# Row constants replicated in DRAM, input loads reordered, and new static orders on all five engines

## What was changed

The row constants (biases and layer norm factors, 10 rows of 256) were one copy in DRAM, which the transfer read anew for each of the 128 partitions. Now DRAM holds 128 copies and each partition reads its own; as many bytes are moved as before. SyncE issues its loads in another order: `xt`, `adj` and `x` are interleaved otherwise, and `x` and `x@1` come ahead of `w.3`, the 1 MB of layer 2's weights. All other engines have a new table with the same steps.

```diff
 ORDER = {
     "tensor": [
-        "k0 q0 k0@1 v0 q0@1 v0@1 s0 s0.1 s0@1 s0.1@1 l1w s0.2 s0.3 k0@2 q0@2 s0.2@1 v0@2 s0.3@1 s0@2 k0@3 p0",
-        "s0.1@2 q0@3 p0@1 v0@3 p0.1 p0.2 s0@3 p0.1@1 p0.2@1 s0.1@3 p0.3@1 p0.3 s0.2@2 s0.3@2 hop0 hop0@1 hop0.1",
-        "hop0.1@1 back0@1 back0 back0.1 back0.1@1 hop0.2@1 hop0.2 hop0.3 hop0.3@1 s0.2@3 s0.3@3 back0.2 back0.3",
-        "back0.2@1 p0@2 hop0.4 hop0.5 hop0.4@1 back0.4 p0.1@2 p0.2@2 back0.5 back0.3@1 p0@3 p0.3@2 hop0.6 hop0.5@1",
...
+        "k0 q0 v0 k0@1 q0@1 v0@1 s0 s0.1 s0@1 s0.1@1 k0@2 l1w s0.2 s0.3 s0.2@1 s0.3@1 q0@2 v0@2 p0 k0@3 q0@3 s0@2",
+        "s0.1@2 p0.1 p0@1 p0.2 p0.1@1 v0@3 p0.2@1 p0.3 p0.3@1 s0@3 s0.1@3 hop0@1 hop0.1@1 hop0 hop0.1 back0@1",
+        "back0.1@1 back0 back0.1 s0.2@2 s0.3@2 hop0.2 hop0.2@1 hop0.3 hop0.3@1 back0.2@1 back0.2 back0.3 s0.2@3",
+        "s0.3@3 hop0.4 hop0.5 p0@2 p0.1@2 back0.4 back0.5 p0.2@2 p0.3@2 hop0.6 hop0.7 hop0@2 hop0.1@2 hop0.4@1",
...
     ],
     "scalar": [
-        "x0 split split.1 x0@1 split.2 k0 k0@1 x0@2 x0@3 q0 q0@1 exp0 exp0.1 exp0@1 l1w exp0.1@1 k0@2 split.3 q0@2",
-        "exp0.2 exp0.3 exp0.2@1 p0 k0@3 exp0.3@1 q0@3 p0@1 exp0@2 p0.1@1 p0.1 exp0.1@2 p0.2 p0.3 p0.2@1 p0.3@1",
-        "exp0@3 hop0@1 hop0 hop0.1 hop0.1@1 exp0.1@3 exp0.2@2 hop0.2 hop0.2@1 hop0.3 hop0.3@1 exp0.3@2 p0@2 hop0.4",
...
+        "x0 split split.1 split.2 k0 x0@1 q0 x0@2 k0@1 x0@3 q0@1 exp0 exp0.1 exp0@1 exp0.1@1 k0@2 l1w exp0.2",
+        "exp0.3 q0@2 p0 exp0.2@1 exp0.3@1 k0@3 q0@3 p0.1 p0.2 p0@1 p0.1@1 exp0@2 p0.2@1 p0.3@1 p0.3 exp0.1@2",
+        "hop0@1 hop0.1@1 hop0 hop0.1 exp0@3 exp0.1@3 hop0.2@1 hop0.2 hop0.3 exp0.2@2 exp0.3@2 hop0.4 hop0.5",
...
     ],
     "gpsimd": [
-        "absent@1 absent absent@2 absent@3 e0@1 e0 e0.1 e0.2 e0.3 e0.1@1 e0.2@1 e0.3@1 e0@2 e0@3 e0.1@2 e0.2@2",
-        "e0.3@2 e0.1@3 e0.2@3 e0.3@3 pow sc pow@1 e1 pow@2 sh sc@1 sc@2 e1@1 sh@1 pow.1 sc.1 pow@3 e1@2 sc@3",
...
+        "absent absent@3 absent@2 absent@1 e0@1 e0 e0.1 e0.1@1 e0.2 e0.3 e0.2@1 e0.3@1 e0@2 e0.1@2 e0.2@2 e0.3@2",
+        "e0@3 e0.1@3 e0.2@3 e0.3@3 pow sc pow@1 sc@1 pow@2 e1 sh pow.1 e1@1 sc@2 sh@1 e1@2 sc.1 sh@2 pow@3 pow.1@1",
...
     ],
     "vector": [
-        "x0 split split.1 x0@1 split.2 v0 x0@2 x0@3 v0@1 fill0 max0 fill0.1 max0.1 fill0@1 max0@1 fill0.1@1 xv",
-        "max0.1@1 rec0 rec0.1 rec0@1 fill0.2 max0.2 fill0.3 l1w max0.3 rec0.1@1 v0@2 fill0.2@1 rec0.2 max0.2@1",
-        "cols rec0.3 fill0.3@1 fill0@2 max0.3@1 fill0.1@2 rec0.2@1 max0@2 max0.1@2 rec0.3@1 v0@3 split.3 fill0@3",
-        "max0@3 fill0.1@3 xv@3 fill0.2@2 max0.1@3 max0.2@2 fill0.3@2 rec0@2 back0@1 rec0.1@2 back0 back0.1",
...
+        "split x0 split.1 split.2 cols x0@1 v0 x0@2 x0@3 v0@1 fill0 max0 fill0.1 max0.1 fill0@1 max0@1 fill0.1@1",
+        "max0.1@1 rec0@1 xv rec0 rec0.1 fill0.2 rec0.1@1 max0.2 fill0.3 max0.3 l1w fill0.2@1 max0.2@1 fill0.3@1",
+        "rec0.2 rec0.3 max0.3@1 v0@2 rec0.2@1 rows fill0@2 fill0.1@2 max0@2 rec0.3@1 max0.1@2 v0@3 fill0@3 max0@3",
+        "fill0.1@3 xv@3 max0.1@3 back0@1 back0 back0.1 fill0.2@2 back0.1@1 max0.2@2 fill0.3@2 rec0@2 rec0.1@2",
...
     ],
     "sync": [
-        "xt xt@1 col bv adj xt@2 xt@3 adj@1 l1 adj@2 adj@3 w.3 x x@1 row x@2 x@3 w.4 adjt w.5 w.6 adjt@1 adjt@2",
+        "xt col bv adj xt@1 adj@1 xt@2 xt@3 adj@2 adj@3 l1 x x@1 w.3 row x@2 x@3 w.4 w.5 adjt w.6 adjt@1 adjt@2",
     ],
 }
@@ -299,10 +299,10 @@
                 if step == "col":
                     sp.dma_start(col[:], cols).then_inc(col_loaded, 16)
                 if step == "bv":
-                    sp.dma_start(row[:, 0:1], rows[0:1].unsqueeze(0).to_broadcast([P, 1, D])).then_inc(bv_loaded, 16)
+                    sp.dma_start(row[:, 0:1], rows[:, 0:1]).then_inc(bv_loaded, 16)
                 if step == "row":
-                    sp.dma_start(row[:, 1:], rows[1:len(ROWS)].unsqueeze(0).to_broadcast([P, len(ROWS) - 1, D])).then_inc(row_loaded, 16)
-                    sp.dma_start(row_once[:], rows[len(ROWS):].unsqueeze(0).to_broadcast([P, len(ROWS_ONCE), D]))\
+                    sp.dma_start(row[:, 1:], rows[:, 1:len(ROWS)]).then_inc(row_loaded, 16)
+                    sp.dma_start(row_once[:], rows[:, len(ROWS):])\
                         .then_inc(row_once_loaded, 16)
                 if step == "adj":
                     sp.dma_start(pairs[it].absent[:], adj[it]).then_inc(pairs[it].adj_loaded, 16)
@@ -984,7 +984,7 @@
         "weights": np.stack([chunked(w[n]) for n in LOADED], axis=1),
         "l1_weights": np.stack([chunked(a) for a in l1], axis=1),
         "cols": np.stack([vec[n].reshape(NC, P) for n in COLS]).reshape(-1, P).T,
-        "rows": np.stack([vec[n] for n in ROWS + ROWS_ONCE]),
+        "rows": np.broadcast_to(np.stack([vec[n] for n in ROWS + ROWS_ONCE]), (P, len(ROWS + ROWS_ONCE), D)),
     }
     arrays = {f"in_{k}": np.ascontiguousarray(a) for k, a in arrays.items()}
     maps = [{k: a[c * PAIRS:(c + 1) * PAIRS] if k in SPLIT_BY_PAIR else a for k, a in arrays.items()}
```

## The computation

```python
# L0: 8 heads of 32, scores masked by adj, softmax; 4 hops z = 0.9 * pros @ z + 0.1 * v
y = x + z;                x = layernorm(y) * gamma0 + beta0
# L1: one head of 256
w = softmax(mask(x @ Wq @ (x @ Wk).T / 16));  y = x + (w @ (x @ Wv)) @ Wo + bo1
x = layernorm(y) * gamma1 + beta1
# L2: 8 heads, one hop
y = x + attn(x) @ Wo + bo2;  x = layernorm(y) * gamma2 + beta2
# L3: for labels 1..4 the mean of x over the neighbours with that label, then a GRU cell
out = relu(concat(means) @ Wd.T + bd)
r = sigmoid(out @ Wri.T + bri + x @ Wrh.T + brh)
z = sigmoid(out @ Wzi.T + bzi + x @ Wzh.T + bzh)
n = tanh(out @ Wni.T + bni + r * (x @ Wnh.T + bnh))
return layernorm((1 - z) * n + z * x) * gamma3 + beta3
```

## The kernel as it stood

| what | value |
|---|---|
| time, median of 3 runs | 233.09 us (232.29 to 234.88) |
| the profiled execution | 235.02 us, span of its slowest core 233.2 us |
| spans of the cores | 228.4 to 233.2 us, mean granted clock 0.977 to 0.984 |
| busy: PE, DVE, ACT, POOL | 212.8, 185.1, 162.1, 76.7 us |
| DMA | 11.38 MB, nearly all in the first 40 us |

### Profiler output for the unedited kernel

One profiled execution on the slowest core, in us unless ns is written; L12 is line 12 of the kernel. 1 busy time (PEld: TensorE's weight loads), 2 busy tenths in 40 slices (PEclk: granted clock), 3 DMA queues, 4 the chain that ended last, 5 costly groups with the idle time before them and its releaser, 6 DMA issues.

```text
span 233.2 us, 5690 instructions; the slowest of 8 cores (228.4 to 233.2 us)
## 1 busy us (share of the span) xinstructions
PE 212.8 (91%) x2202; PEld 193.4 (83%) x2202; DVE 185.1 (79%) x443; ACT 162.1 (69%) x526; POOL 76.7 (33%) x82
## 2 busy tenths in 40 slices
PE   7899699899999989699998988999999999999960
PEld 7898688788989879589997967887888998999950
DVE  0458489998589899696999999999768656858885
ACT  2475599999998776638899998997545564263530
POOL 1023147056231573952376455536001000000111
PEclk9999999999999999958999999999999999999996
DMA  6999995000000000000000000000000000100111
GB/s 152 121 319 270 346 319 193 4 3 1 6 3 0 3 0 6 0 0 3 1 0 3 0 3 0 6 0 0 3 0 3 0 0 0 48 1 3 44 46 45
DMA packets 5354, 11.38 MB, mean 49 GB/s; under 512 B 720, under 2 KB 2896, under 8 KB 4944
## 3 DMA queue, kind: packets, MB, share of 16 engines
q1 hardware_dynamic: 4896, 10.24, 15.0%
q10 hardware_dynamic: 432, 0.79, 1.5%
HBM read 9.98 MB, written 1.05 MB: 47 GB/s over the span
## 4 chain that ended last, share of the span: by engine, by line
PE 44%; DVE 26%; ACT 11%; DMA 6%; SPq 5%; issue 3%; POOL 3%; POOLq 0%; ACTq 0%; DVEq 0%
PE bank_A L329 10%; PE bank_B L329 9%; DMA xn<-in_x 6%; ACT E L600 5%; PE bank_B L523 4%; DVE y L831 4%; PE bank_A L377 3%; PE bank_B L377 3%; DVE xT_lo L837 2%; PE bank_A L352 2%; SPq L308 2%; DVE nmax L789 2%; ACT E L606 2%; DVE stats L818 2%; PE bank_A L523 2%
## 5 line engine op out<-in xcount | busy, mean ns | idle before, releaser
L716 POOL TENSOR_TENSOR E<-E,rsum 128x512 f32<-128x512 f32 x32 | 34.4, 1085 | 40.1 <-DVE rsum L793 40.1
L600 ACT ACTIVATE E<-bank_A,nmax 128x128 f32<-128x128 f32 x64 | 23.5, 427 | 3.8 <-DVE nmax L789 3.8
L600 ACT ACTIVATE E<-bank_B,nmax 128x128 f32<-128x128 f32 x64 | 23.5, 427 | 3.2 <-DVE nmax L789 3.1
L363 PE MATMUL bank_A<-kT,qT 32*128 32x128 f32 x128 | 19.8, 293 | 3.7 <-ACT E L600 2.7
L363 PEld LDWEIGHTS bank_A<-kT,qT 32*128 32x128 f32 x128 | 16.4, 194 | 7.2 <-ACT E L600 4.1
L727 POOL TENSOR_TENSOR rstd<-var,minus_half 128x1 f32<-128x1 f32 x8 | 4.4, 557 | 49.4 <-DVE var L945 49.4
L363 PE MATMUL bank_B<-kT,qT 32*128 32x128 f32 x128 | 19.9, 294 | 0.0
L329 PE MATMUL bank_B<-xT_hi,w_hi 128*128 128x256 f32 x64 | 18.3, 306 | 1.7 <-DVE xT_lo L837 0.8
L724 POOL TENSOR_TENSOR rstd<-var,minus_half 128x2 f32<-128x2 f32 x12 | 8.8, 732 | 33.0 <-DVE var L827 33.0
L329 PE MATMUL bank_A<-xT_hi,w_hi 128*128 128x256 f32 x64 | 17.3, 293 | 0.0
L329 PE MATMUL bank_B<-xT_hi,w_lo 128*128 128x256 f32 x64 | 17.2, 289 | 0.0
(11 more groups left out here) (203 smaller groups left out, 771.3 us busy)
## 6 DMA issues: line engine op xcount, KB each, us to landing
w_in<-in_weights SPq DMA_DIRECT2D x3, 1024.0 KB, 18.8
xT<-in_xt SPq DMA_DIRECT2D x4, 256.0 KB, 9.3
l_in<-in_l_weights SPq DMA_DIRECT2D x2, 512.0 KB, 8.9
xn<-in_x SPq DMA_DIRECT2D x4, 256.0 KB, 14.6
out<-xn SPq DMA_DIRECT2D x8, 128.0 KB, 1.7
row<-in_rows SPq DMA_DIRECT2D x1, 896.0 KB, 15.6
w_in<-in_weights ACTq DMA_DIRECT2D x3, 256.0 KB, 7.4
absent<-in_adj SPq DMA_DIRECT2D x4, 128.0 KB, 10.4
```

The costliest lines, as they stand in the source:

```text
L363: mm = nc.tensor.matmul(bank[:, at:at + P], p.qT[hs, c, ns], p.kT[hs, c, ns], start=True, stop=True)
L600: a = nc.scalar.activation(p.E[:, part].rearrange("p g c n -> p (g c) n")[:, k], p.AB[part % 2][:, k * P:(k + 1) * P], ACT.Exp, bias=p.nma ...
L716: nc.gpsimd.tensor_tensor(e, e, p.rsum[:, part].unsqueeze(2).to_broadcast([P, SB, P]), ALU.mult).then_inc(mine, 1)
```

## Timing with the edit

New time over old: 0.9882, so faster.

The changed kernel took 231.08 us (median), the kernel before 233.16 us in the same comparison. The ratio is 0.9882, 95% interval 0.9834 to 0.9929: faster by 1.2%. It is estimated from all the executions compared and so is not quite the quotient of the two medians, 0.991.

What follows compares the result with a forecast made beforehand. Past 40 us TensorE was taken to bound the kernel, so gains must come from its idle time and low clock: 233.1 less 2 (start) less 1.5 (middle), about 229.6; forecast 229.7 us, 8 times in 10 within 225.5 to 234.5.

Steps and rivals of the forecast that it cites:

- The step on the replication: At 9 to 12 us, DMA engines 0.90 busy at only 102 GB/s: replicating the constants may give back 0.5 to 1 us.
- The step on the load order: At 20 to 40 us, x ahead of w.3 (3.4 us of traffic) and xv two steps back remove most of VectorE's 3.1 us wait.
- The 2 us of the start: Net gain forecast from the kernel's start, with load order, replication and the cost of v0 ahead of k0@1: about 2 us.
- The step on the middle: At 80 to 160 us, new orders may give back 1.5 us of 6.0 us idle and at most 3.6 us of low clock.
- The step on v0 ahead of k0@1: At the start, running v0 ahead of k0@1, when its weights come third, costs perhaps 1 us.
- The tail: The kernel's end, where TensorE has little left to do, keeps its last steps: no gain.
- The way to a slower end: Interleaving of pairs 1 and 2 misses its times; middle waits outgrow the start's gain by 2 us, low clock repeats: 237 us.

## Afterwards

### Why the prediction was right, and where a step of it missed

**The outcome.** 229.7 us was forecast, 231.08 us was measured, inside the range of 225.5 to 234.5. By the medians that is a gain of 2.1 us, by the ratio 2.8 us, where 3.4 were expected. That it came so near is in part luck: one term was too small, one was credited with a gain that another made, and one came out about right from only one of its two sources.

**The main cause** is in two parts, and neither gives the whole gain alone. The engines' new tables make the core of each neighbouring pair that ends first end 1.6 us sooner (229.3 to 227.7 us). The time, though, is that of the slowest core. With the constants in one small array in DRAM, one core of each neighbouring pair gets its first loads late, and it eats this gain: with the tables alone the kernel took 1.0003 of the time before. Copies for each partition free that core: with the copies alone the ratio was 0.9939, with copies and tables 0.9898, with all three parts of the change 0.9882, and with all but the copies 0.9982. The 1.0% between the last two is clear of the noise. What the tables add to the copies is not so by the ratios (0.9916 to 0.9962 against 0.9833 to 0.9963), but the first core of a pair shows it: 229.0 us with the copies alone, 227.7 with the tables too.

**The step on the replication was right in kind and too small.** The 128 copies of the constants were to give back 0.5 to 1 us. Copies alone are worth 0.6% of 233 us, 1.4 us, and taken out of the changed kernel they cost 1.0%, 2.3 us. The clue was read right: DMA engines 0.90 busy at 102 GB/s. What was missed is that this was the profile of the slowest core alone. Over 6 to 12 us its neighbour, core 0, moved 240 GB/s to its 123. The table of cores hinted at more, with spans between 228.4 and 233.2 us.

**The step on the load order fails.** The prediction took VectorE's wait of 3.1 us for xn, the input x, as a matter of the queue's order, to be cured by issuing x ahead of 1 MB of weights, and made it most of a 2 us gain at the start. The wait was on cores 1, 3, 5 and 6 only (3.1, 1.3, 0.3 and 1.7 us), those whose loads were held back. With the copies alone it was gone on all of them, and TensorE's idle time in 20 to 40 us fell from 2.49 us to 0.23 on core 1 and from 0.89 to 0.24 on core 3, with x still behind the weights. With the new load order alone the wait was gone as well, but the kernel took 237.77 us, 1.8% more: xT of pair 1 came later than the old tables wanted it (ScalarE of core 1 waited 6.6 us for xT in place of 3.0). Beside copies and tables the new order is worth 0.2% by the ratios, which the noise of half a per cent does not resolve. The 2 us of the start did come on the profiled cores, by another cause.

**The step on the middle: the size held, from one of its two sources.** 1.5 us were to come out of idle time and the low clock together. The first core of a pair gained 1.6 us, but not from idle time. In the two profiles the first cores (0, 2, 4 and 7 before, 1, 2, 4 and 6 after) have TensorE idle for 17.4 to 17.7 us of the span before and 17.9 to 18.0 after, while the same 2202 matmuls keep it busy for 211.1 to 212.8 us before and 209.2 to 209.8 after. On the profiled cores, the slowest, idle time in 80 to 160 us was 6.01 us before and 6.22 after, and TensorE's wait of nearly 2 us behind GpSimd is in both kernels, at another place. Before, core 1 (start us, length us):

```profile
94.21 2.28 DVE L752 TENSOR_TENSOR w_lo<-w_in,w_hi 128x2048 fp32r<-128x2048 f32 x1
94.31 3.33 POOL L733 TENSOR_TENSOR xn<-y,row 128x512 f32<-128x512 f32 x1 [0.48 <-DVE y L831]
...
97.61 0.68 POOL L724 TENSOR_TENSOR rstd<-var,minus_half 128x2 f32<-128x2 f32 x1
...
98.32 0.99 DVE L831 TENSOR_SCALAR y<-bank_A,mv,rstd 128x256 f32<-128x256 f32 x2 [1.83 <-POOL rstd L724]
...
99.37 0.66 PE L352 MATMUL bank_A<-ident,y 128*128 128x128 f32 x4 [1.97 <-DVE y L831]
```

After, core 7:

```profile
73.28 2.27 DVE L752 TENSOR_TENSOR w_lo<-w_in,w_hi 128x2048 fp32r<-128x2048 f32 x1
73.45 2.58 POOL L720 TENSOR_TENSOR E<-E,rsum 128x256 f32<-128x256 f32 x1 [1.74 <-DVE rsum L849]
...
76.08 0.67 PE L473 MATMUL bank_B<-ident,E 128*128 128x128 f32 x2 [1.92 <-POOL E L720]
```

Both times VectorE splits a 128x2048 block of weights in about 2.3 us, w.4 before and w.3 after, so these are two collisions of one kind and not one that was shifted. A GpSimd multiplication that starts 0.1 to 0.2 us later ends 1.15 us, respectively 0.5 us, after the split. The same multiplications take 1.3 us and 0.61 us elsewhere, so GpSimd makes next to no headway while VectorE works. Before, the factors rstd stand behind the multiplication on GpSimd, VectorE waits 1.83 us for them, and TensorE waits 1.97 us for VectorE's y; after, TensorE waits for the multiplication itself. Waits of 1.9 to 2.0 us stand there on all eight cores of both kernels. By the Trainium skill, SBUF — State Buffer, section "Who interferes with whom", a VectorE instruction with two SBUF inputs and a GpSimd instruction that reads SBUF contend for a shared read interface; the trace agrees, with 3.33 us in place of 1.3 and 2.58 in place of 0.61.

What differs is the clock. Before, every core had a stretch at the lower clock, six of the eight soon after that wait. Core 1:

```profile
95.00:100.00 5.00, 2.75 (x21) 2.10 (x19) 3.17 (x5) 3.52 (x9) 5.00 (x4) 0.99 0.00 0
100.00:105.00 5.00, 4.97 (x30) 4.75 (x30) 4.49 (x7) 1.93 (x4) 2.41 (x2) 0.50 0.00 0
105.00:110.00 5.00, 5.00 (x37) 5.00 (x37) 2.83 (x9) 4.23 (x19) 1.17 (x2) 0.83 0.00 0
```

After, core 7 and core 4:

```profile
75.00:80.00 5.00, 3.92 (x20) 3.92 (x21) 1.93 (x4) 2.80 (x6) 2.25 (x2) 0.66 0.02 3
```
```profile
75.00:80.00 5.00, 4.25 (x36) 4.13 (x37) 3.18 (x8) 3.39 (x10) 1.94 (x2) 1.00 0.02 3
```

Core 1 of the kernel before was granted 1.2 GHz throughout 100 to 105 us (0.50) and for about a third of the next 5 us. After the change core 7 was granted 0.66 over 5 us, and core 4, with the same wait, never left 2.4 GHz there. In the profiled executions cores 0, 3, 5 and 7 had such a stretch after the change and ended at 227.8 to 229.2 us; the other four ended at 227.1 to 227.7. On the first cores of the two profiles the mean clock in 80 to 160 us was 0.96 or 0.98 before, which is an estimated 3.2 or 1.6 us of TensorE's time, and 1.00 after. That is as much as its busy time fell, some 2.4 us in the mean, with 0.4 us more of idle time against it. So the gain of the tables is read as the low-clock stretch that half of the cores no longer have; no run put it back by itself, so this is argued and not shown. Why four of eight cores kept the high clock behind the new wait, and two of eight behind the old, was not tried.

**The step on v0 ahead of k0@1**, the value projection of pair 0 ahead of the key projection of pair 1, was priced at perhaps 1 us. On the profiled cores TensorE is idle 2.61 us in 0 to 20 us after the change, 2.29 before, but on cores 0, 2 and 7 before and on four cores after it is 1.5 us. So no row shows a cost of 1 us, and it was not tested by itself. The tail was to keep its length, which nothing measured here contradicts.

**The way to a slower end did not come about.** New waits in the middle were to grow by 2 us beyond what the start gives back and bring a second stretch at the low clock, worth 3.6 us, for 237 us; added up, 233.1, 2 and 3.6 are 238.7. The long wait kept its size, and low-clock stretches became fewer. A smaller slip: the 1.05 MB of w.3 at 296 GB/s are 3.5 us of traffic and not 3.4.

**What stays open: why the small array.** Holding a core back took both 128 reads of one row and the small array. With copies of all rows but the first, and the first (bv0, 1 KB) read so from a separate 10 KB array, the kernel took 0.9955 of the time before, and one core of each pair moved 62 to 100 GB/s in 6 to 9 us. With bv0 read so from the 1.3 MB array, the ratio was 0.9882, and one core of eight fell to 98 GB/s. With every constant read from one place of the large array none fell under 173. The Trainium skill, HBM Reference, says ahead of its first section that the memory is shared between pairs of cores; the trace agrees as far as the late core is always one of a neighbouring pair. That both cores of a pair read out of one part of the memory when their arrays are small would explain this, but where the arrays lie was not varied, so it is only argued. With all ten rows read from the small array the ratio was 0.9982, and whether the other nine rows account for the rest is not shown.

### What to carry to other kernels

A program on several cores is as slow as its slowest core, so read the table of cores first, and then the same stretch on a core that ended early: a wait that only the late cores have is not a matter of the schedule. Busy DMA engines that move a third of what they move elsewhere (0.90 busy at 102 GB/s, against 307) point to the transfers themselves, and a 128 KB read of one small row by all partitions, early in the queue, was followed by a stall that delayed the loads behind it by 4 us on a core that was held back here. Load order and static tables belong together: the new load order alone cost 1.8%, the new tables alone gave nothing, and the tables' gain reached the slowest core only together with the copies.

### What the runs showed of the hardware that was not expected

- A read of one 1 KB row by 128 partitions, from a 10 KB array, slowed one core of each neighbouring pair to 62 to 100 GB/s in 6 to 9 us with the new load order (39 to 83 with all ten rows in the small array), and left its neighbour at 196 to 290; the same read from an array of 1.3 MB mostly did not.
- Which core of the pair is late changes: in 31 executions of the kernel before, core 1 ended after core 0 in 19 and before it in 12.
- A GpSimd multiplication of 128x512 took 3.33 us in place of 1.3 when it started 0.1 us behind a VectorE subtraction of 128x2048 with both inputs in SBUF.
- A wait of TensorE of 1.9 us was followed by the lower clock on some cores and not on others of the same execution (0.66 on core 7 and 1.00 on core 4 in 75 to 80 us).
